# One more upper piece counted by VectorE, new reading order, and a new order of the middle of a two-layer masked convolution

## What was changed

ScalarE no longer reads upper piece 11; VectorE counts it with four `bn_stats`. The orders of loads, counts and reads are new, and the totals of the lower chunks (s) come behind more parts. The matmul of the totals is in part 33 behind two matmuls, not in part 32 behind four. In the middle, the copies that stood at squares 7 and 14 now stand behind the last f32 parts r2 and r5. `PLAN0` has the same letters in another order: mixes (f) now stand between the parts (r).

```diff
-UPS_SUMMED = tuple(range(14))
+UPS_SUMMED = (0, 1, 2, 3, 4, 5, 6, 7, 8, 9, 10, 12, 13)
-COPIES_AT_SQUARES, COPIES_AT_STEPS = (7, 14, 23, 25, 26), (0, 1, 2, 3, 4, 7, 10, 13)
+COPIES_AT_PARTS, COPIES_AT_SQUARES, COPIES_AT_STEPS = (2, 5), (23, 25, 26), (0, 1, 2, 3, 4, 7, 10, 13)
-LOADS = "xxxxxxxxxxxyxxuxyxuxxuyxuxuyxxuuxyxuxuuxuxuuxuuu"
-COUNTS = "xxxxxxoxoxoxxoxooyoxxoxoyoxxoxoyoxoxoyoxoxooxmoyoxoxoooxoxoooxsoohab"
-ACT_READS = "ooooooooUUooUoUoUUooUUoUUoooUUoUUoooUUoUoUoUUoUoUoUUoUUoUoUUUo"
+LOADS = "xxxxxxxxxxyxxuxyxuxuxyxuxuuxyxuxuyxuxuuxuxxxuuuu"
+COUNTS = "xxxxxxoxoxoxxooyoxxoxooyxoxoxoyxoxooxoyoxoxomoyoxoxoooxouoxxoxooshaob"
+ACT_READS = "oooooooUoUooUoUUoUoUoUUoUUoUooUUoUoUooUUooUUoUoUoooUoUUUoUUo"
-HOOK_PART, HOOK_AFTER = 32, 4
+HOOK_PART, HOOK_AFTER = 33, 2
-UP2_PIECES = UP_PER + len(pieces_of(UP_SHARE))
+NUP1 = NUP - UP_LAST - len(UPS_SUMMED)
+UP2_PIECES = NUP1 * UP_PER + UP_PER + len(pieces_of(UP_SHARE))
 PLAN0 = """
-    rWhrsrpwphppfglfrlgpxpppuryvfhplrfgfgfpzpffApBYpoghpfgigpofpfkgfigkcffgopgfpggiflpgZkgppgffphofflikgfogggifppdpfpkfofgggikpgfoggifgk
+    rWhhlrlwrsxpfppfpphrfpfuvgflpgppgrArfgpppgpffpgffgfBffggpgpgohcipyofikkpfpgpogfzipgfplgkhfpfpofpgiflgkfpofgfgiggYdkgggffoiggpZkoifkg
     """
@@ middle, ScalarE
                 elif letter == "r":
                     early_out(FIRST_PARTS + k)
+                    if k in COPIES_AT_PARTS:
+                        copy_upper()
@@ counting, VectorE
-            low_n, up_n = LOW_COUNT / N_GROUP, (UP_WORDS + UP_SHARE) / N_GROUP
+            low_n, up_n = LOW_COUNT / N_GROUP, ((NUP1 + 1) * UP_WORDS + UP_SHARE) / N_GROUP
+                elif what == UP:
+                    dve.wait_ge(s_up[which % NBIG], 16 * (which // NBIG + 1))
+                    up_at = count(big[which % NBIG], UP_WORDS, up_at)
```

## The program it belongs to

```python
x = x + conv(gn(x), L0_weight)      # 16 channels of 2048x2048, f32
x = x + conv(gn(x), L1_weight)

def conv(x, weight):                # depthwise, 6 x 11 taps
    mask = tril(ones(H, W))
    xm = where(mask, x, 0)
    y = conv_general_dilated(xm, weight[:, None], padding=((5, 0), (5, 5)), feature_group_count=C)
    return where(mask, y, 0)

def gn(v):                          # 8 groups of 2 channels: one group per core
    m, s = mean(v over the group), var(v over the group)
    return (v - m) / sqrt(s + 1e-5)
```

## Where the time went without the edit

| what | value |
|---|---|
| median of 3 | 383.38 us (382.1 to 385.55) |
| profiled execution: own time; span of its slowest core | 385.64 us; 383.8 us |
| spans of the eight cores | 370.6 to 383.8 us |
| busy TensorE / VectorE / ScalarE / GpSimd | 357.1 / 281.5 / 221.7 / 147.6 us |
| one pass of ScalarE over an upper piece (L868) | 1942 ns, 30 passes, 58.3 us |
| one `bn_stats` of VectorE (L1018) | 565 ns, 88 of them, 44.7 us |
| copies of upper pieces (out_u<-xu) | 14 of 1023.5 KB, 7.7 us to landing |

### Its profile

The page is one execution under the profiler, slowest core; times in us unless marked ns, Lnnn a source line. Parts: engine busy times, 40 slices in busy tenths (PEclk is TensorE's granted clock), DMA queues, the critical chain, the costliest instruction groups (busy, mean ns, idle before and its releaser), DMA issues.

```text
span 383.8 us, 6422 instructions; the slowest of 8 cores (370.6 to 383.8 us)
## 1 busy us (share of the span) xinstructions
PE 357.1 (93%) x2267; PEld 239.7 (62%) x2267; DVE 281.5 (73%) x514; ACT 221.7 (58%) x296; POOL 147.6 (38%) x328
## 2 busy tenths in 40 slices
PE   8999999999997699999848987999979999999994
PEld 3897655988775466645413543555546777875694
DVE  4576574565539949998749568688779999988872
ACT  1116657557889325599966792457663655545452
POOL 2566776744665502599200002103102332332223
PEclk9999999999999969999986998999998999999999
DMA  7999999999999391059975483397972748654333
GB/s 184 318 324 329 325 336 328 334 334 323 337 310 228 68 278 62 1 135 266 284 217 183 118 292 110 119 256 167 287 239 98 215 156 267 185 202 172 138 139 112
DMA packets 17184, 84.24 MB, mean 220 GB/s; under 512 B 2208, under 2 KB 4896, under 8 KB 16416
## 3 DMA queue, kind: packets, MB, share of 16 engines
q1 hardware_dynamic: 16704, 69.16, 56.6%
q10 hardware_dynamic: 448, 14.67, 13.7%
HBM read 63.90 MB, written 34.59 MB: 257 GB/s over the span
## 4 chain that ended last, share of the span: by engine, by line
PE 62%; DVE 12%; issue 10%; POOL 5%; DMA 5%; ACT 4%; POOLq 0%; DVEq 0%; ACTq 0%
PE psum L1437 26%; PE psum L1501 24%; PE psum L1319 6%; DMA big<-xs 5%; DVE store L1287 3%; POOL store L806 3%; ACT store L976 2%; PE psum L1522 2%; PE psum L1369 2%; PE psum L1546 1%; DVE store L1265 1%; DVE big L1289 1%; PE psum L1367 1%; DVE big L1282 1%; DVE junk L1263 1%
## 5 line engine op out<-in xcount | busy, mean ns | idle before, releaser
L1501 PE MATMUL psum<-store,wparts 128*128 128x448 f16 (+39 forms) x795 | 86.1, 258 | 2.9 <-DVE big L1282 2.9
L1501 PEld LDWEIGHTS psum<-store,wparts 128*128 128x128 f16 x795 | 58.5, 98 | 23.8 <-issue 4.2
L1026 DVE TENSOR_TENSOR store<-psum,store 128x640 f32<-128x640 f32 (+10 forms) x38 | 32.0, 844 | 45.2 <-ACT store L857 44.8
L868 ACT ACTIVATE junk<-big,sc 128x2047 bf16<-128x2047 f32 (+1 forms) x30 | 58.3, 1942 | 1.5 <-DMA big<-xu 0.4
L1319 PE MATMUL psum<-store,wparts 128*128 128x472 f16 (+10 forms) x264 | 52.0, 349 | 6.9 <-DVE store L1166 6.7
L857 ACT ACTIVATE store<-psum 128x320 f32<-128x320 f32 (+10 forms) x38 | 16.8, 443 | 67.2 <-PE psum L1437 66.0
L1437 PE MATMUL psum<-store,edge_parts 128*128 128x320 f32 (+36 forms) x174 | 49.8, 412 | 3.0 <-DVE store L1026 2.8
L1437 PE MATMUL psum<-store,bands 128*128 128x320 f32 (+36 forms) x174 | 50.1, 414 | 0.0
L1018 DVE BATCH_NORM_STATS2 bn<-store 128x6 f32<-128x512 f32 (+4 forms) x88 | 44.7, 565 | 2.4 <-DMA store<-xl 2.2
L1319 PEld LDWEIGHTS psum<-store,wparts 128*128 128x128 f16 x264 | 26.1, 100 | 29.5 <-issue 11.0
L967 ACT ACTIVATE big<-psum,sc 128x352 f32<-128x352 f32 (+13 forms) x30 | 22.4, 746 | 31.8 <-PE psum L1501 30.0
(11 more groups left out here) (226 smaller groups left out, 535.7 us busy)
## 6 DMA issues: line engine op xcount, KB each, us to landing
big<-xu SPq DMA_DIRECT2D x15, 1023.5 KB, 26.2
out_u<-xu ACTq DMA_DIRECT2D x14, 1023.5 KB, 7.7
store<-xl SPq DMA_DIRECT2D x2, 1032.0 KB, 16.3
out_u<-big SPq DMA_DIRECT2D x2, 1023.5 KB, 12.8
store<-xl SPq DMA_DIRECT2D x2, 968.0 KB, 29.7
store<-xl SPq DMA_DIRECT2D x2, 904.0 KB, 23.2
out_l<-big SPq DMA_DIRECT2D x2, 896.0 KB, 5.0
store<-xl SPq DMA_DIRECT2D x2, 840.0 KB, 25.7
```

Of the source, the lines that this page charges most:

```text
L868: A.activation(junk[:, at:UP_WORDS], big[n % NBIG][:, at:UP_WORDS], (ACT.Identity, ACT.Square)[power], bias=NEG_SHIFT, accum_out=acc_up[:, ...
L1026: V.tensor_tensor(y, part_both(n), y[:, 1:2].broadcast_to([P, 2, y.shape[-1]]), ALU.add).then_inc(s_raw, 1)
L1501: ins = T.matmul(out[r][:, t:t + cnt, k0:], wt, src[:, :, k0:], start=r not in started, stop=last_of[r] == j)
```

## Expected

TensorE, busy 93% of the span, was taken as the bound, so only its idle or slowed time counts. 383.4 - 3 (first totals) - 4 (middle) = 376.4 us; predicted 376.5 us, range 370 to 383.

## Measured

The edit saved 2.5% of the run time.

The changed kernel takes 373.9 us (373.35 to 374.34, four runs) against 383.37 us for the kernel before (382.1 to 385.55): ratio 0.975, interval 0.9704 to 0.9796, a gain of 9.5 us. Medians in this document are of all executions, and three of the 19 of the kernel before and two of the ten of the kernel with only the first stage new, in the first set of experiments, fell into a second, slower state; ratios and intervals are of the fast ones, which give the same gains within 0.5 us. The profiled execution took 374.34 us and the span of its slowest core, core 5, is 372.4 us. The cores now lie within 3.6 us (368.8 to 372.4 us); before they lay within 13.2 us (370.6 to 383.8 us), and the metric is the slowest. The profiled execution of the kernel before took 385.6 us, more than its median.

A forecast was written before the change was run, and what follows sets the result against it.

The forecast's parts named there:

- The middle: From 150 to 210 us: earlier mixes and two moved copies shorten the waits for shifted x; 4 us counted.
- the empty stretch: 150 to 160 us: DMA engines move nothing, since the ring of shifted x is full and no mix freed it.
- The full 9 us: Middle: possible gain from freeing the ring earlier and moving two 1 MB copies into the empty stretch, before halving.
- The feared push: 150 to 160 us: early mixes push splits and sums back on VectorE, busy 9.96 of 10 us; half counted.
- The first totals: End of first statistics: most of TensorE's 5.5 us waiting goes, totals come about 1 us earlier; gain 3 us.
- The way to the slower side: 150 to 180 us: mixes delay TensorE's inputs, new 6 to 8 us wait plus slow clock, 386 us; slower chance 0.10.

The follow-up runs named there:

- only the first stage new: Changed kernel with new counting, reading and loading orders, piece 11 on VectorE and later totals matmul, but old middle order and copy places: 381.14 us against 383.8.
- the middle alone: Changed kernel with the new middle order and new copy places, but loads, counts, reads and totals matmul as before: 376.67 us, ratio 0.9789.

## Afterwards

### Why the prediction was right

The forecast was 376.5 us with a range of 370 to 383; measured were 373.9 us, 9.5 us under the kernel before, where 7 us were forecast.

**The main cause.** Two copies of 1 MB from input to output stood in ScalarE's queue where they ran, at 166 and 180 us, beside the loads of shifted x. On six of the eight cores VectorE waited 6 to 7.5 us at a time for such a load, and TensorE behind it as long. Moving these two copies alone to 144 and 158 us, into a stretch where the DMA engines had stood still, took the kernel from 383.8 to 376.6 us; the changed kernel with only these two copies put back took 382.2 us. That is about 7 of the 9.5 us. Each copy slowed the loads issued beside it: on core 0 loads of 704 KB landed in 12.7 us with both copies in place and in 5.6 us with both moved. Either copy moved alone already ended the long wait.

**The middle, forecast 4 us, measured 7.** This term is the one that was mis-sized. The prediction saw the wait, its price with the slow clock behind it (9 us) and the empty stretch, and then halved it, because mixes placed early would push VectorE's other work back. That put the gain on the mixes as much as on the copies. The runs show that the copies alone bring it and need none of VectorE's time, so the reason for halving does not hold. The full 9 us would have been too much, though: the middle got 7 us shorter, about TensorE's wait alone (6.7 to 7.5 us on six cores). The new order, mixes between the last f32 parts, brought nothing that the runs resolve: 376.7 us with it against 376.6 us without it where the first stage is the old one, and 382.2 against 381.1 us where the first stage is new and the copies are old; with the new first stage and the moved copies it was not taken out by itself. The empty stretch was there as the prediction said, with the queue of the loads waiting up to 28.7 us in one piece for a mix on core 4, but it was not without mixes: two short ones ran in it, at 151.0 and 153.5 us. The feared push is there but small: the f32 parts take 1.3 us more with the new order (145.1 against 143.8 us).

**The first totals, forecast 3 us, measured 2.7.** The prediction expected most of TensorE's 5.5 us of waiting to go and the totals to come 1 us earlier. With the new counting, reading and loading orders alone the kernel took 381.1 us against 383.8. The size is right, in part by luck, since the mechanism is right only in part. The two waits of TensorE did shrink, from 2.76 and 2.72 us to 0.76 and 1.25 us between the slowest cores of the two kernels. But the totals did not come earlier: the matmul of the totals stood a median of 121.7 us behind the first f32 part before and stands 122.7 us behind it after, because it now sits one part later. And on the median core of the changed kernel the f32 parts end only 0.7 us sooner.

What the prediction left out is the slow clock behind the stall. With the old first stage six cores of the kernel before waited 2.8 us for a part not yet summed, and their clock then stood at the lower level for 3.4 us. On core 2 the wait for the part was 1.0 us and the low clock of 3.4 us came behind a wait of 2.7 us for the totals. On core 4, the slowest, the clock stayed up behind the first 2.8 us, TensorE ran into the wait for the totals as well, another 2.7 us, and then had the low clock for 6.6 of the ten us from 130 to 140:

```profile
core 4: us, PE busy (x) PEld busy (x) DVE busy (x) ACT busy (x) POOL busy (x), PEclk, DMA share, GB/s
120.00:130.00 10.00, 7.24 (x31) 5.05 (x30) 9.76 (x17) 7.22 (x10) 4.78 (x6) 1.00 0.45 98
130.00:140.00 10.00, 7.28 (x18) 4.20 (x17) 6.92 (x23) 1.25 (x3) 4.11 (x6) 0.67 0.96 232
```

At the lower level work takes about twice as long (six matmuls of 128x416 took 3.02 us there and 1.62 us at full clock), so 6.6 us of it cost some 3.3 us and 3.4 us cost 1.7 us. Core 4 thus lost 8.8 us, and its f32 parts took 150 us against 146. A core of this kind was the slowest of the eight in four of the five kernels with the old first stage that were profiled. With only the first stage new these waits are 1.8 to 2.5 us in three or four pieces, no core's clock falls there, and the f32 parts are 5.7 us shorter on the worst core (144.5 against 150.2 us) and 2.0 us on the median one (143.8 against 145.8 us). So the slow clock is over a third of what the worst core lost. Windows of core 0 of the kernel before (TensorE's busy us second, its clock third from the end):

```profile
120.00:130.00 10.00, 7.24 (x26) 4.97 (x24) 9.66 (x21) 6.28 (x9) 3.51 (x5) 0.83 0.54 122
```

and of core 0 of the changed kernel:

```profile
120.00:130.00 10.00, 10.00 (x41) 6.73 (x40) 8.73 (x20) 7.50 (x12) 7.18 (x8) 1.00 0.52 137
```

The Trainium skill (TensorE: Matmul & The Clock Gate, section "What's actually happening") describes the low clock as the state in which the engine rests and from which activity lifts it; these two rows agree: the clock is low where TensorE had waited 2.8 us, and full where it had not. Core 4's clock, up behind the same wait, shows that a wait of this length is not always followed by the low clock.

**The way to the slower side did not open.** It rested on a new wait of 6 to 8 us at 150 to 180 us. TensorE is a little less busy there than before (8.33 of 10 us from 150 to 160 us, where it was 10.00), but at full clock, its longest wait for VectorE in the middle is 2.7 us, and the f32 parts end no later.

**The sum.** 2.7 us from the first stage alone and 7.1 us from the middle alone make 9.8 us; together they gave 9.5 us, the same within the noise.

Why two cores of the kernel before had no long wait is open. Their copies landed in 7.6 us and their loads of 704 KB in 9.6 us (core 5), against 12.0 and 12.7 us on core 0, so the same queue order met faster transfers. The Trainium skill (HBM Reference, section "Specifications (TRN2)") says that two cores share the bandwidth of a memory domain; no run here shows that this is the reason.

### What to carry to other kernels

A bulk copy that nothing waits for still takes the DMA engines from the loads beside it: list when each such copy is in flight, and put it where the share of the DMA engines is near zero, before reordering any compute. Where the time is that of the slowest core, read the same wait on all cores; a core without the wait is a free experiment on what removing it gives (here core 5, whose middle stage took 63.7 us against 70.6). Price a stall of TensorE with the slow clock behind it: here 3.4 us at half speed behind a stall of 2.8 us, which added 1.7 us to it.

### What the runs showed of the hardware

- On core 0 loads of 704 KB took 5.6 us to landing and loads of 640 KB 8.4 us with no copy issued in the same stretch, and 12.7 and 15.3 us with two copies of 1 MB issued 13 us apart in it; the copies took 12.0 us themselves. With one copy of the two only the loads issued beside it were slow: 13.3 us for 640 KB and 7.2 us for 704 KB with the early one left, 5.8 and 11.0 us with the late one left. In neither case did a long wait follow.
- In the same program a stall of TensorE of 2.8 us was followed by 3.4 us of low clock on six cores and by none on core 4, where a second stall of 2.7 us, 6.3 us later, was followed by 6.6 us of it. A core with both stalls and the long low clock was in four of the five traces with the old first stage, each time another one (core 4 in the kernel before, core 3 with the new middle alone, cores 2 and 6 with one copy moved). Stalls of 1.0 and 2.7 us were followed by 3.4 us of low clock on core 2 of the kernel before. Stalls of 0.8 and 1.3 us, 5 us apart, in the changed kernel's core 5 left its clock up.
